# Preparing the weights of a GNN layer stack: the first weight ahead, the others between the tasks of the first two batches

## The diff under test

W1 and b1 are loaded ahead of `adj`. W1 is turned ahead of TensorE's `dn`, and its scale is worked out by VectorE ahead of `hmat`, its high half by ScalarE ahead of `m` and its low half by VectorE ahead of `m`. The other 15 loads are issued behind the last transfer of `ht`. W2 is turned ahead of `gt`, W3 ahead of `z`, the value weights ahead of `m2`, and the value-out product stands ahead of `h1t`. Maxima of the loaded weights are taken ahead of VectorE's `z`, scales of the query, value and W3 groups ahead of `x1`; the query and value halves are made ahead of `h1` and `h1t`, the remaining scales at the first two `qk` tasks, the halves of the value-out product and of W3 at the third, and those of Wout, w and w·a in F of batch 1. Wout is loaded into `opiece` instead of `pt`. The masks of batch 0 get their factor later, by two small operations. The products that read a weight wait for its half. What the diff leaves out are those waits, the new semaphores, and counts.

```diff
-        wofull = pt[:, 0].rearrange("p i e j n -> p (i e j n)").bitcast(F32).rearrange("p (n d) -> p n d", n=PAIRS)
+        wofull = opiece[:].rearrange("p s c n -> p (s c n)").bitcast(F32).rearrange("p (n d) -> p n d", n=PAIRS)
...
+            def load_first_weight():
+                sp.dma_start(yz[:, 0:HD, 0:D], W1.rearrange("(t p) d -> p t d", p=P)).then_inc(s_w1load, 16)
+                sp.dma_start(b1row[:], b1.partition_broadcast(P)).then_inc(s_b1load, 16)
             def load_weights():
-                sp.dma_start(yz[:, 0:HD, 0:D], W1.rearrange("(t p) d -> p t d", p=P)).then_inc(s_wload, 16)
...
+                else:
+                    load_first_weight()
...
-                if not b.before().exists():
-                    load_weights()
...
+                if t == NT - 1 and not b.before().exists():
+                    load_weights()
...
-            def copy_weights():
...
+            def copy_weight(first, targets):
+                for n, tile in enumerate(targets, first):
                     act.wait_ge(s_wturn, n + 1)
-                    width = tile.shape[-1]
-                    act.activation(tile, psS[n % 2][:, 0:width], ACT.Copy).then_inc(s_wcopy, 1)
+                    act.activation(tile, psS[n % 2][:, 0:tile.shape[-1]], ACT.Copy).then_inc(s_wcopy, 1)
+            def copy_w2():
+                copy_weight(FD, [w2t[:, h, :] for h in range(HD)])
+            def copy_w3():
+                copy_weight(FD + HD, [w3full[:, f, half * D:(half + 1) * D] for f in range(FD) for half in range(2)])
+            def copy_wv():
+                copy_weight(FD + HD + 2 * FD, [wvt[:, n, :] for n in range(PAIRS)])
...
+            def copy_value_out():
                 for f in range(FD):
                     act.wait_ge(s_wvo, f + 1)
                     act.activation(wvofull[:, f, :], psS[f][:, 0:D], ACT.Copy).then_inc(s_wcopy, 1)
+            def copy_w1():
+                copy_weight(0, [w1full[:, f, :] for f in range(FD)])
+                act.wait_ge(s_const, 7)
             def first_weight():
-                act.wait_ge(s_wscale, 15)
+                act.wait_ge(s_w1scale, 6)
                 act.activation(w1s[:, 0], w1full, ACT.Copy, scale=wscale[:, 0:1]).then_inc(s_whigh, 1)
+            def query_weights():
+                act.wait_ge(s_wscale, 8)
+                for high, full in ((wqks[:, 0], qkfull), (wvs[:, 0], vfull)):
+                    act.activation(high, full, ACT.Copy, scale=wscale[:, 1:2]).then_inc(s_whigh, 1)
             def other_weights():
-                for high, full, group in ((wqks[:, 0], qkfull, 1), (wvs[:, 0], vfull, 1),
-                                          (w3s[:, 0], w3full, 2), (wo[:, 0], wofull, 3), (wvo[:, 0], wvofull, 4),
+                act.wait_ge(s_wscale, 18)
+                for high, full, group in ((wvo[:, 0], wvofull, 4), (w3s[:, 0], w3full, 2)):
+                    act.activation(high, full, ACT.Copy, scale=wscale[:, group:group + 1]).then_inc(s_whigh, 1)
+            def last_weights():
+                for high, full, group in ((wo[:, 0], wofull, 3),
                                           (wy[:, 0, :, 0:D], wfull, 5), (wy[:, 0, :, D:D + 1], wacol[:].unsqueeze(2), 6)):
-                    act.wait_ge(s_wscale, 15)
                     act.activation(high, full, ACT.Copy, scale=wscale[:, group:group + 1]).then_inc(s_whigh, 1)
             def mask(b):
...
+            def scaled_masks(b):
+                first = not b.before().exists()
+                act.activation(zscale[:, b.slot], mcol8[:], ACT.Copy, scale=1.0 if first else wmix[:, 0:1])                    .then_inc(mask_done, 1)
+                if b.before(3).exists():
+                    act.wait_ge(by_dve["gz"], b.before(3).nth(4, 4))
+                act.activation(gmask[:, b.index % 3], mcol8[:], ACT.Copy, scale=1.0 if first else wmix[:, 1:2])                    .then_inc(mask_done, 1)
+            def scale_first_masks():
+                act.wait_ge(mask_done, 4)
+                act.activation(zscale[:, 0], zscale[:, 0], ACT.Copy, scale=wmix[:, 0:1]).then_inc(s_mixed, 1)
+                act.activation(gmask[:, 0], gmask[:, 0], ACT.Copy, scale=wmix[:, 1:2]).then_inc(s_mixed, 1)
             def ln1_apply(b):
                 if not b.before().exists():
-                    other_weights()
...
+                    copy_w2()
+                if b.index == 1:
+                    last_weights()
+                scaled_masks(b)
...
             def z(b, t):
+                if t == 0 and not b.before().exists():
+                    copy_w3()
                 act.wait_ge(ready["z"], b.nth(4, t + 1))
                 act.activation(hz[:, t, 0:D], bank_of(b, "z", t)[:, 0:D], ACT.Copy).then_inc(by_act["z"], 1)
             def m2(b, t):
+                if t == 0 and not b.before().exists():
+                    copy_wv()
                 act.wait_ge(ready["m2"], b.nth(4, t + 1))
                 act.activation(mm[:, t, 0, :], bank_of(b, "m2", t)[:, 0:D], ACT.Copy,
                                scale=binv[:, t:t + 1]).then_inc(by_act["m2"], 1)
             def h1(b):
+                if not b.before().exists():
+                    query_weights()
+                    copy_value_out()
...
+                if p == 1 and c == 0 and not b.before().exists():
+                    other_weights()
+                    scale_first_masks()
...
-            def weight_maxima():
-                dve.wait_ge(s_wload, 16 * 17)
+            def power_scales(groups, done, count):
...
+                dve.tensor_scalar(wscale[:, groups], wscale[:, groups], W_RANGE, None, ALU.mult).then_inc(done, 1)
+            def first_scale():
+                dve.wait_ge(s_wcopy, FD)
+                dve.tensor_reduce(wmax[:, 0, 0:1], w1full, AXES[2], ALU.max, apply_absolute_value=True).then_inc(s_w1max, 1)
+                dve.wait_ge(s_w1max, 1)
+                dve.wait_ge(s_const, 7)
+                dve.tensor_scalar(hb[:, 0, 0:P], ident[:], wmax[:, 0, 0:1], None, ALU.mult).then_inc(s_w1max, 1)
+                dve.wait_ge(s_w1spread, 1)
+                dve.tensor_reduce(wpow[:, 0:1], psS[2][:, 0:P], AX_X, ALU.max).then_inc(s_w1scale, 1)
+                power_scales(slice(0, 1), s_w1scale, 1)
+                dve.tensor_scalar(wback[:, 0:1], wpow[:, 0:1], 1 / (W_RANGE * U_SCALE), None, ALU.mult).then_inc(s_w1scale, 1)
+            def first_low():
+                dve.wait_ge(s_whigh, 1)
+                dve.scalar_tensor_tensor(w1s[:, 1], w1full, wscale[:, 0:1], w1s[:, 0], ALU.mult, ALU.subtract).then_inc(s_wlow, 1)
+            def loaded_maxima():
+                dve.wait_ge(s_wload, 16 * 15)
                 for f in range(FD):
                     dve.tensor_tensor_reduce(hb[:, f, :], wfull[:, f, :], arow, 1.0, 0.0, ALU.mult, ALU.add,
                                              wacol[:, f:f + 1]).then_inc(s_wa, 1)
-                dve.wait_ge(s_wa, FD)
-                dve.wait_ge(s_const, 7)
                 for target, full in ((wmax[:, 1, 0:1], qkfull), (wmax[:, 1, 1:2], vfull), (wmax[:, 3, 0:1], wofull),
-                                     (wmax[:, 5, 0:1], wfull), (wmax[:, 6, 0:1], wacol[:])):
+                                     (wmax[:, 5, 0:1], wfull)):
                     dve.tensor_reduce(target, full, AXES[len(full.shape) - 1], ALU.max,
                                       apply_absolute_value=True).then_inc(s_wmax, 1)
+                dve.wait_ge(s_wa, FD)
+                dve.tensor_reduce(wmax[:, 6, 0:1], wacol[:], AX_X, ALU.max, apply_absolute_value=True).then_inc(s_wmax, 1)
+                dve.wait_ge(s_wcopy, FD + HD + 2 * FD)
+                dve.tensor_reduce(wmax[:, 2, 0:1], w3full, AXES[2], ALU.max, apply_absolute_value=True).then_inc(s_wmax, 1)
+                dve.wait_ge(s_wmax, 6)
+                dve.tensor_tensor(wmax[:, 1, 0:1], wmax[:, 1, 0:1], wmax[:, 1, 1:2], ALU.max).then_inc(s_wmax, 1)
+                dve.wait_ge(s_wmax, 7)
+                for group in (1, 2, 3):
+                    dve.tensor_scalar(hb[:, group, 0:P], ident[:], wmax[:, group, 0:1], None, ALU.mult).then_inc(s_wmax, 1)
+            def query_scales():
+                dve.wait_ge(s_w1spread, 2)
+                dve.tensor_reduce(wpow[:, 1:4], psS[2][:, 0:3 * P].rearrange("p (g n) -> p g n", g=3), AX_X, ALU.max)\
+                    .then_inc(s_wscale, 1)
+                power_scales(slice(1, 4), s_wscale, 1)
...
+            def query_lows():
+                for n, (parts_, full) in enumerate(((wqks, qkfull), (wvs, vfull))):
+                    dve.wait_ge(s_whigh, n + 2)
+                    dve.scalar_tensor_tensor(parts_[:, 1], full, wscale[:, 1:2], parts_[:, 0], ALU.mult,
+                                             ALU.subtract).then_inc(s_wlow, 1)
+            def copied_maxima():
                 dve.wait_ge(s_wcopy, FD + HD + 2 * FD + PAIRS + FD)
-                for target, full in ((wmax[:, 0, 0:1], w1full), (wmax[:, 2, 0:1], w3full), (wmax[:, 4, 0:1], wvofull)):
```

(110 more changed lines are left out.)

67 lines of the change are left out of this document (18 added, 49 removed).

## What the kernel has to compute

```python
def layernorm(x):                       # eps 1e-5, no gain
    ...
h = relu(layernorm(x))                  # x: (16, 512, 256); adj: (16, 512, 512)
# stage 1: hypergraph conv, twice.  H = (adj != 0); w = adj[:, 0, :]
#   conv(h, W, b) = Dn * (H @ (Be * (H.T @ (h @ W.T)))) + b,  Dn = 1/(H @ w), Be = 1/H.sum(axis=1)
y = relu(conv(h, W1, b1)); y = layernorm(y) * gamma + beta
x = x + conv(y, W2, b2) + h
# stage 2: 8-head attention plus graph terms
h = relu(layernorm(x)); q, k, v = split(h @ Wqkv)
attn = 0.33 * softmax(q @ k.T / 8, masked) + 0.33 * adj + 0.33 * exp(-adj)
x = x + (attn @ v) @ Wout + bout
# stage 3: tanh/leaky pair attention with w, a;  stage 4: relu([h, adj @ h / deg] @ W3.T)
h = relu(layernorm(x)); y = h @ w; s = y @ a
A = exp(leaky(8 * tanh((s_i + s_j) / 8))) * adj
x = x + (A / A.sum(-1) * adj.sum(-1)) @ h @ w
h = relu(layernorm(x)); x = x + relu(concat([h, adj @ h / deg]) @ W3.T)
```

## The kernel as it stood

| | |
|---|---|
| median of 3 runs | 1961.17 us (1961.09 to 1964.64) |
| the profiled execution's own time | 1959.52 us |
| its span in the trace | 1957.8 us |
| PE busy | 1833.8 us (94%) |
| DVE busy | 1405.8 us (72%) |
| ACT busy | 1474.6 us (75%) |
| POOL busy | 788.7 us (40%) |

### One profiled run, no edit

One profiled execution on the slowest core, in us unless ns is written; L12 is line 12 of the kernel. 1 busy time (PEld: TensorE's weight loads), 2 busy tenths in 40 slices (PEclk: granted clock), 3 DMA queues, 4 the chain that ended last, 5 costly groups with the idle time before them and its releaser, 6 DMA issues.

```text
span 1957.8 us, 45907 instructions
## 1 busy us (share of the span) xinstructions
PE 1833.8 (94%) x16286; PEld 1257.3 (64%) x16286; DVE 1405.8 (72%) x3452; ACT 1474.6 (75%) x3001; POOL 788.7 (40%) x732
## 2 busy tenths in 40 slices
PE   3679999999999999999999999999999999999866
PEld 2436566676767666676766667676766667676554
DVE  3567776868687786868778686868778686876722
ACT  2467787879778787878869787987878787896822
POOL 1032443534354352535345353434435353534421
PEclk9779999999999999999999999999999999999988
DMA  5036756657575765657576665757566565655730
GB/s 138 30 60 110 150 95 126 112 105 141 98 151 95 142 107 126 111 93 161 95 147 99 130 105 103 148 98 147 95 144 104 116 125 90 156 96 107 119 74 11
DMA packets 706800, 218.41 MB, mean 112 GB/s; under 512 B 669456, under 2 KB 689552, under 8 KB 706576
## 3 DMA queue, kind: packets, MB, share of 16 engines
q1 hardware_dynamic: 706576, 215.49, 59.0%
HBM read 47.62 MB, written 8.39 MB: 29 GB/s over the span
## 4 chain that ended last, share of the span: by engine, by line
PE 69%; ACT 9%; issue 6%; DVE 5%; SPq 5%; DMA 4%; POOL 1%; ACTq 0%; DVEq 0%; POOLq 0%
PE bank L1175 19%; PE psS L1296 7%; PE psO L1314 7%; PE bank L1230 6%; PE bank L1376 5%; PE bank L1323 5%; PE bank L1332 4%; DMA pt<-pieces 3%; PE bank L1248 3%; PE bank L1361 2%; ACT rows L736 2%; SPq L467 2%; PE bank L1258 2%; PE bank L1239 1%; PE bank L1195 1%
## 5 line engine op out<-in xcount | busy, mean ns | idle before, releaser
L559 POOL TENSOR_TENSOR pieces<-rows,pieces 128x1024 f16<-128x1024 f32 x128 | 273.6, 2138 | 396.4 <-ACT pieces L749 396.4
L1006 DVE CUSTOM_DVE_ANT_0 rows<-psS,mbias,escale 128x512 f32<-128x512 f32 x512 | 371.6, 745 | 81.9 <-PE psS L1296 56.2
L736 ACT ACTIVATE rows<-rows,lowest 128x512 f32<-128x512 f32 x512 | 365.9, 719 | 67.0 <-DVE lowest L1006 66.8
L749 ACT ACTIVATE pieces<-rows 128x1024 f16<-128x1024 f32 x256 | 270.2, 1056 | 3.6 <-DMA pt<-pieces 2.1
L1314 PEld LDWEIGHTS psO<-vs,pt 128*128 128x128 f16 x6144 | 205.3, 98 | 51.9 <-DMA pt<-pieces 20.7
L1314 PE MATMUL psO<-vs,pt 128*128 128x64 f16 x6144 | 216.1, 194 | 16.9 <-DMA pt<-pieces 16.6
L1296 PE MATMUL psS<-qk 64*128 64x512 f16 x1536 | 212.4, 382 | 11.8 <-DVE lowest L1006 11.7
L1175 PE MATMUL bank<-cols,wqks 128*128 128x512 f16 x768 | 186.2, 387 | 3.0 <-DVE cols L991 3.0
L553 POOL TENSOR_TENSOR th<-th,adjb 128x512 f32<-128x512 f32 x64 | 82.1, 1283 | 202.5 <-ACT th L766 202.5
L1014 DVE TENSOR_TENSOR pieces<-rows,pieces 128x1024 f16<-128x1024 f32 x128 | 156.8, 1225 | 8.0 <-ACT pieces L749 8.0
L577 POOL TENSOR_TENSOR th<-th,adjb 128x512 f32<-128x512 f32 x64 | 85.7, 1351 | 144.6 <-ACT th L800 144.6
(11 more groups left out here) (178 smaller groups left out, 3997.3 us busy)
## 6 DMA issues: line engine op xcount, KB each, us to landing
rbuf<-in_adj_dram SPq DMA_DIRECT2D x16, 1024.0 KB, 6.1
adjb<-in_adj_dram SPq DMA_DIRECT2D x64, 256.0 KB, 3.6
xs<-in_x_dram SPq DMA_DIRECT2D x16, 512.0 KB, 8.2
pt<-pieces SPq DMA_TRANSPOSE x512, 3.3
out_dram<-hb SPq DMA_DIRECT2D x16, 512.0 KB, 3.0
mrow<-in_nodemask_dram SPq DMA_DIRECT2D x16, 64.0 KB, 7.9
th<-in_L_gnn_W_dram SPq DMA_DIRECT2D x2, 512.0 KB, 8.7
adjb<-in_L_gnn_W_qkv_dram SPq DMA_DIRECT2D x4, 256.0 KB, 5.1
```

What stands on the lines that cost most here:

```text
L559: pool.tensor_tensor(pieces[:, n % PIECE_SLOTS, 1], rows[:, n % ROW_SLOTS], pieces[:, n % PIECE_SLOTS, 0], ALU.subtract).then_inc(low_done ...
L736: act.activation(rows[:, slot, e, :], rows[:, slot, e, :], ACT.Exp, bias=lowest[:, slot, e:e + 1], scale=-1.0, accum_out=esum[:, p % 2, t, ...
L749: act.activation(pieces[:, n % PIECE_SLOTS, 0], rows[:, n % ROW_SLOTS], ACT.Copy).then_inc(high_done, 1)
L1006: dve.tensor_tensor_reduce(rows[:, slot, e, :], psS[b.nth(2 * PAIR_TILES, g) % 3][:], mbias[:, b.slot], escale[:, b.slot, k % NT:k % NT + ...
```

## Timing with the edit

New time over old: 0.988, so faster.

The changed kernel takes 1939.64 us (median of 4 runs, 1937.3 to 1941.21), beside 1961.47 us for the kernel before in the same comparison. The ratio is 0.988, 95% interval 0.9865 to 0.9894: faster by over 0.2%, 21.8 us by the medians. The forecast was 1947 us with a range of 1940 to 1956. The profiled execution took 1939.49 us, its span is 1937.8 us (1957.8 before).

What follows compares the result with a forecast made beforehand. The prediction took PE to bound the kernel in steady state, at 94% of the span, with the gain in part 0: 25.5 us saved less 11.5 given back is 14 us, giving 1947 us, range 1940 to 1956.

Steps and rivals of the forecast that it cites:

- price of TensorE's clock: Part 0, first batch: PE idles until `m`, so `m` and `u` may run at the lower clock; 3 us lost.
- `m` 17.5 us earlier: Start of part 0: `hmat` waits for W1's load and scale until 11.5, `m` starts at 25; 17.5 us saved.
- Maxima and scales leave the way from `m` to W1's products: Part 0, between `m` and the W1 products: maxima and scales no longer stand there; 5 us saved.
- Layer norm without ScalarE's weight copies ahead: Part 0, layer norm: ScalarE copies weights from 65.98 until past 72, the norm needs perhaps half; 3 us saved.
- W3 and value tiles: Given back: four W3 tiles and four value tiles at the pace of 12 tiles in 6.2 us; 4 us lost.
- Scales and maxima before `x1`: Given back: scales and maxima of weights placed before `x1` and `qk`; 1.5 us lost.
- Halves in part 1: Given back: weight halves made in batches 0 and 1 of part 1; 3 us lost.

## Afterwards

### Why the prediction was right in direction and 7 us short

The main cause of the measured gain of 21.8 us (ratio 0.988, interval 0.9865 to 0.9894) is that the first batch's products of `m` (H.T @ h, its first large product) no longer wait for the preparation of all weights: they start at 24.75 us in place of 42.95, 18.2 us earlier, and the rest of the weight work was spread over gaps of later tasks, so that the lead was not given back. Both parts are needed. With the 15 other loads put back ahead of the transposing transfers, `m` started at 32.2 and the kernel took 0.41% more than the changed one, 8 us. With W1 ahead but all other weights prepared in one block ahead of `gt` (the turning behind the first layer norm), `m` still started at 24.7, but `ln1_apply` (that layer norm) only at 71.3 (72.7 before), and 17.4 us of the gain were gone. The two losses (8 and 17.4 us) add up to more than the gain, so they are not shares of it.

The step of the prediction that failed is its price of TensorE's clock: a loss of 3 us, and nothing for what the lower clock cost the kernel before. The runs showed a loss of 2.6 us in `m` and gains of 1.35 us in W1's products and 2.2 in `z` (the product with W2), +0.9 us in sum.

Point by point:

- *`m` 17.5 us earlier, since `hmat` would start at 11.5 and `m` at 25.* Right: 11.1, 24.75, 18.2 us.
- *Maxima and scales leave the way from `m` to W1's products: 5 us.* Right: that stretch shrank by 2.0 us with `m` itself 2.6 us slower, so they were worth 4.6.
- *The clock: `m` and `u` may run at the lower level for the first time, 3 us lost.* This is the step that failed. The loss in `m` was real: its products were 0.21 us apart in place of 0.11 until 30 us, and with TensorE kept busy ahead of `m` they were 0.11 apart from the first. In other executions with TensorE idle ahead of `m` the loss was 1.3 to 2.6 us. `u` (the product with H behind `m`) had no loss (3.63 us in both kernels). But the prediction read the granted clock of 0.50 at 68 to 72 us of the kernel before, while TensorE stood idle, and never asked what those waits cost the tasks behind. They cost W1's products 1.35 us and `z` 2.1 to 2.2 us (the kernel before shows 0.65 at 56 to 60 us and 0.50 at 80 to 84), which the changed kernel got back since the waits were shorter: 6.70 to 5.35 and 9.28 to 7.07. Keeping TensorE busy in the kernel before gave the same 5.35 and 7.17. The clock was so worth +0.9 us in sum where -3 was forecast, a difference of 3.9 us.
- *Layer norm without ScalarE's weight copies ahead: 3 us.* Right in size, 3.4, but ScalarE's copies alone were not the cause. Before, they ended at 72.4 and `ln1_apply` began at 72.69, yet GpSimd's layer norm operations, which `ln1_apply` also needs, ended only at 71.52, with 1.82 and 1.12 us in place of 0.20 each for the last two, beside VectorE's weight passes. An estimate from these rows: without the copies alone 1.2 us, and the rest came since VectorE's passes left this place too. No run separates the two.
- *W3 and value tiles given back at 4 us.* Too dear: 0.8 and 1.0. The forecast read a pace of 0.52 us a tile from 12 tiles between 33.16 and 39.39; the first of W2 was turned at 32.30 already, so 11 stood there, 0.57 each, which makes the price dearer still. This is the pace of tiles in a row; here some of each group's turning and copying ran beside work of other engines.
- *Scales and maxima before `x1` (second product with H) and `qk` (first of the attention): 1.5 us.* About 0.1. The chain there ran through the scales of the layer norm.
- *Halves in part 1: 3 us.* 2.0 by the start of batch 1's `hmat`; in the kernel with the block, which has none of them there, the same stretch was 1.6 us shorter. Nothing beyond that was seen from the halves of batch 1: 0.2 us, where two executions of the changed kernel differ by 1.0 in that stretch.
- *Missed on the other side:* the low query halves were put on VectorE beside GpSimd's layer norm operations, which took 4.8 us from first to last in place of 1.8. That is 2.9 us lost on the chain. With VectorE held until GpSimd was done, the 2.9 us came back. The trace of the kernel before had the same effect in the first layer norm (1.82 and 1.12 us in place of 0.20 each, as said there); the prediction did not look there for a loss elsewhere. The Trainium skill says, in GPSIMD Engine Reference, 1. Specifications, that GpSimd shares its SBUF interface with VectorE and that contention comes with VectorE instructions that have two SBUF inputs. The passes of the low halves have two, and the trace agrees: 0.20 and 1.01 us alone, 2.22 and 1.92 beside the two passes.

The start of batch 1 was 20.3 us earlier, and the span kept 20.0, 6 more than the 14 of the forecast: 3.9 from the clock, 2.2 from the W3 and value tiles, 2.1 from the later scales, maxima and halves, 0.7 from the start of `m` and 0.4 from the first layer norm, less 0.4 on maxima and scales and the 2.9 that were not foreseen. That this last loss hid part of the wrong charges was luck. The medians differ by 21.8, 1.8 more than the two profiled spans.

Two things stay open. Of the 3.4 us (low halves later) and 1.5 us (TensorE kept busy) that were saved at batch 1, little was left by batch 2 against the first execution of the changed kernel, beside 10.2 us at the low clock near 185 us in place of 3.4. The changed kernel itself, run once more, had the same 10.2 us, so no edit is needed to bring them; what does was not tested. And the kernel before with TensorE kept busy gained 6.5 us by its ratio, where its trace shows 4.4 up to `h1`: the interval of 3.7 to 9.2 us holds both, so the clock's price over the whole run is known only roughly.

### What to carry to other kernels

When a first batch runs as one chain, sort its preparation by first use and put each later piece into a wait that exists; in one block its own waits add up, and here TensorE fell to the lower clock in them (16 products took 6.33 us in place of 3.73). Price the clock in both directions: look at what TensorE's present waits cost the products behind them before charging a change for new ones. Before moving a VectorE pass beside a small GpSimd operation on the critical chain, look for that pair elsewhere in the trace.

### What the runs showed of the hardware

- A low clock stretch follows TensorE's waits and outlasts them. Before, TensorE idled from 64.5 to 75.7 us, the granted clock was 0.50 from 68 us, and stayed there until 84, through `gt` and half of `z`. With products that nobody reads in the same wait (and 10 more ahead of W1's products) it stayed at 1.00. The Trainium skill puts it so in TensorE: Matmul & The Clock Gate, Part 1: the default state is throttled, "and activity releases the throttle". The trace agrees: 9.28 us of `z` behind the wait, 7.17 behind the added work.
- The windows give a granted clock of 1.00 for the first 30 us of the changed kernel, while its products of `m` were 0.21 us apart, half the later pace of 0.11. So at the start of these traces the pace of products is to be read, not that column.
- Two GpSimd operations on 128x4 elements took 2.22 and 1.92 us in place of 0.20 and 1.01 beside two VectorE passes of 2.32 and 1.28 us. The first ended 0.06 us after the first pass, and so did the two slow operations of the kernel before (70.32 and 71.52, passes until 70.26 and 71.46): in these three cases a short operation took about what was left of the pass.
